# Experts of a two-block transformer: the first product turned round, the weights of the tile's expert copied ahead, the second bias added by VectorE

### What is the reference?

```python
# block 0
h = jax.nn.gelu(jnp.einsum('tc,ech->eth', xt, w1) + b1[:, None, :], approximate=False)
out_all = jnp.einsum('eth,ehc->etc', h, w2) + b2[:, None, :]
out = jnp.take_along_axis(out_all, expert[None, :, None], axis=0)[0]
...
# block 1
for e in range(E):
    h = jax.nn.relu(x_flat @ W1[e] + b1[e])
    y = h @ W2[e] + b2[e]
    out = out + weights[:, e:e + 1] * y
```

### Which lines change?

The first product is computed transposed: six blocks of 128 hidden columns of the weights are the stationary side, and the 128 transposed rows of x move. The result has the hidden units on partitions, so that the activation writes what the second product takes, and the hidden transposes with their PSUM tile and their copy are gone. The expert's first weights are copied for each tile to a tile of their own with fixed addresses, rows 0 to 95 by ScalarE and the other 97 (with the bias) by VectorE, two buffers each. The second bias is loaded into all 128 partitions, and VectorE adds it while it copies the result from PSUM. The PSUM tiles of the transposed x and of y are split into two banks each.

```diff
--- before.py
+++ after.py
@@ -1263,7 +1263,7 @@
             sb0 = lambda n, shape, dt=F32: outer.enter_context(nc.sbuf_tensor(f"{name}_{n}", shape, dt))
             w1 = [sb0(f"w1_{k}", [97, E, F]) for k in range(2)]
             w2 = sb0("w2", [128, E, FC, C])
-            b2 = sb0("b2", [1, E, C])
+            b2 = sb0("b2", [128, E, C])
             pos = [sb0(f"pos{t}", [128, RT], U32) for t in range(TOPK)]
             weight = [sb0(f"weight{t}", [128, RT]) for t in range(TOPK)]
             expert_of = sb0("expert_of", [128, tiles], I32)
@@ -1347,7 +1347,7 @@
                 sp.dma_start(w1[1][CA:CA + 1, :, :], b1_d.rearrange("(a e) f -> a e f", a=1)).then_inc(weights_in, 16)
                 for e in range(E):
                     sp.dma_start(w2[:, e, :, :], w2_d[e].rearrange("(q p) c -> p q c", p=128)).then_inc(weights_in, 16)
-                sp.dma_start(b2[:, :, :], b2_d.rearrange("(a e) c -> a e c", a=1)).then_inc(weights_in, 16)
+                sp.dma_start(b2[:, :, :], b2_d.partition_broadcast(128)).then_inc(weights_in, 16)
                 if TOPK == 2:
 
                     sp.dma_start(sorted_y.rearrange("(t p) c -> p t c", p=128),
@@ -1571,21 +1571,21 @@
             sem = lambda n: self.semaphore(ctx, f"{name}_{n}")
             x_in_buf = [sb(f"x_tile{s}", [128, C]) for s in range(2)]
             xt = [sb(f"xt{s}", [97, 2, 128]) for s in range(2)]
-            hid = [sb(f"hid{s}", [128, F]) for s in range(2)]
-            hidT = sb("hidT", [128, FC, 128])
+            hidT = [sb(f"hidT{s}", [128, FC, 128]) for s in range(2)]
+            w1_now = [[sb(f"w1_now{k}{s}", [97, F]) for s in range(2)] for k in range(2)]
             y = [sb(f"y{s}", [128, C]) for s in range(2)]
             wait_mark = sb("wait_mark", [128, 2, 8])
-            psX, psY = ps("x_turned", [128, 2, 256]), ps("y", [128, 2, 256])
+            psX = [ps(f"x_turned{s}", [128, 512]) for s in range(2)]
+            psY = [ps(f"y{s}", [128, 512]) for s in range(2)]
             psH = [ps(f"hid{s}", [128, 2, 512]) for s in range(2)]
-            psT = ps("hid_turned", [128, 2, 512])
...
+            w1_lower = [sem(f"w1_lower{s}") for s in range(2)]
+            w1_upper = [sem(f"w1_upper{s}") for s in range(2)]
...
-            t_done = [sem(f"t_done{s}") for s in range(2)]
-            t_kept = [sem(f"t_kept{s}") for s in range(2)]
...
@@ -1662,53 +1662,47 @@
             def _(pe):
                 def turn_x(n, s):
                     pe.wait_ge(x_in[s], n * 16 + 16)
+                    pe.wait_ge(x_kept[s], n + 1)
                     for k in range(2):
-                        mm = pe.transpose(psX[0:CA, s, 128 * k:128 * k + 128], x_in_buf[s][:, CA * k:CA * k + CA], self.ident[:, :])
+                        mm = pe.transpose(psX[s][0:CA, 128 * k:128 * k + 128], x_in_buf[s][:, CA * k:CA * k + CA], self.ident[:, :])
                     mm.then_inc(x_turned[s], 1)
 
                 def expert(n, s):
                     return pe.value_load(expert_of[0:1, bass.ds(n * 2 + s, 1)], min_val=0, max_val=E - 1)
 
                 def first_product(n, s):
-                    e = expert(n, s)
-                    pe.wait_ge(x_kept[s], n + 1)
-                    for half in range(2):
+                    pe.wait_ge(w1_lower[s], n + 1)
+                    pe.wait_ge(w1_upper[s], n + 1)
+                    pe.wait_ge(x_kept[s], n + 2)
+                    pe.wait_ge(h_kept[s], n + 1)
+                    for q in range(FC):
                         for k in range(2):
                             r = CA + k
-                            mm = pe.matmul(psH[s][:, half, 0:F // 2], xt[s][0:r, k, :],
-                                           w1[k][0:r, :, :].rearrange("c e f -> c (e f)")[:, bass.ds(e * F + half * (F // 2), F // 2)],
-                                           start=(k == 0), stop=(k == 1))
+                            mm = pe.matmul(psH[s][:, q // 3, 128 * (q % 3):128 * (q % 3) + 128],
+                                           w1_now[k][s][0:r, 128 * q:128 * q + 128],
+                                           xt[s][0:r, k, :], start=(k == 0), stop=(k == 1))
                     mm.then_inc(h_done[s], 1)
-
-                def turn_hidden(n, s):
-                    pe.wait_ge(h_kept[s], n + 1)
-                    for q in range(FC):
-                        mm = pe.transpose(psT[:, q // 3, 128 * (q % 3):128 * (q % 3) + 128], hid[s][:, 128 * q:128 * q + 128],
-                                          self.ident[:, :])
-                    mm.then_inc(t_done[s], 1)
 
                 def second_product(n, s):
                     e = expert(n, s)
-                    pe.wait_ge(y_kept[1 - s], n + 1 + s)
-                    pe.wait_ge(t_kept[s], n + 1)
+                    pe.wait_ge(h_kept[s], n + 2)
+                    pe.wait_ge(y_kept[s], n + 1)
                     for q in range(FC):
-                        pe.matmul(psY[:, s, 0:C], hidT[:, q, :],
-                                  w2[:, :, :, :].rearrange("p e q c -> p (e q c)")[:, bass.ds(e * (FC * C) + q * C, C)],
-                                  start=(q == 0), stop=False)
-                    pe.matmul(psY[:, s, 0:C], self.ones[0:1, 0:128], b2[:, :, :].rearrange("a e c -> a (e c)")[:, bass.ds(e * C, C)],
-                              start=False, stop=True).then_inc(y_done[s], 1)
+                        mm = pe.matmul(psY[s][:, 0:C], hidT[s][:, q, :],
+                                       w2[:, :, :, :].rearrange("p e q c -> p (e q c)")[:, bass.ds(e * (FC * C) + q * C, C)],
+                                       start=(q == 0), stop=(q == FC - 1))
+                    mm.then_inc(y_done[s], 1)
 
                 pe.wait_ge(weights_in, 16 * (4 + E))
                 pe.wait_ge(ones_made, 2)
+                for s in range(2):
+                    pe.sem_inc(y_done[s], 1)
                 turn_x(0, 0)
-                pe.wait_ge(x_kept[0], 1)
                 turn_x(0, 1)
                 first_product(0, 0)
 
                 def step(n, s):
 
-
-                    turn_hidden(n, s)
                     first_product(n + s, 1 - s)
                     turn_x(n + 1, s)
                     second_product(n, s)
@@ -1716,48 +1710,71 @@
                 over_tiles(pe, 0, step, BODY, tiles - 2)
                 for t in range(tiles - 2, tiles):
                     n, s = t // 2, t % 2
-                    turn_hidden(n, s)
                     if t + 1 < tiles:
                         first_product(n + s, 1 - s)
                     second_product(n, s)
 
             @block.scalar
             def _(act):
+                def pick_w1(n, s):
+                    e = act.value_load(expert_of[0:1, bass.ds(n * 2 + s, 1)], min_val=0, max_val=E - 1)
+                    act.activation(w1_now[0][s][0:CA, :], w1[0][0:CA, :, :].rearrange("c e f -> c (e f)")[:, bass.ds(e * F, F)], ACT.Copy)\
+                       .then_inc(w1_lower[s], 1)
+
+                act.wait_ge(weights_in, 16 * (4 + E))
+                for s in range(2):
+                    act.sem_inc(h_kept[s], 1)
+                    pick_w1(0, s)
+
+                def activate(n, s):
+                    act.wait_ge(h_done[s], n + 1)
+                    act.wait_ge(y_done[s], n + 1)
+                    act.activation(hidT[s][:, :, :].rearrange("f (a q) p -> f a (q p)", a=2), psH[s][:, :, 0:F // 2], func)\
+                       .then_inc(h_kept[s], 1)
+
                 def step(n, s):
-                    act.wait_ge(h_done[s], n + 1)
-                    act.activation(hid[s][:, :].rearrange("p (a f) -> p a f", a=2), psH[s][:, :, 0:F // 2], func).then_inc(h_kept[s], 1)
-
-                over_tiles(act, 0, step, tiles // 2, tiles)
+                    activate(n, s)
+                    pick_w1(n + 1, s)
+
+                over_tiles(act, 0, step, BODY, tiles - 2)
+                for t in range(tiles - 2, tiles):
+                    activate(t // 2, t % 2)
 
             @block.vector
             def _(dve):
+                def pick_w1(n, s):
+                    e = dve.value_load(expert_of[0:1, bass.ds(n * 2 + s, 1)], min_val=0, max_val=E - 1)
+                    dve.tensor_copy(w1_now[1][s][0:CB + 1, :], w1[1][0:CB + 1, :, :].rearrange("c e f -> c (e f)")[:, bass.ds(e * F, F)])\
+                       .then_inc(w1_upper[s], 1)
+
                 def keep_x(n, s):
                     dve.wait_ge(x_turned[s], n + 1)
-                    dve.tensor_copy(xt[s][0:CA, :, :], psX[0:CA, s, :].rearrange("c (k p) -> c k p", k=2)).then_inc(x_kept[s], 1)
-
-                def keep_hidden(n, s):
-                    dve.wait_ge(t_done[s], n + 1)
-                    dve.tensor_copy(hidT[:, :, :].rearrange("f (a q) p -> f a (q p)", a=2), psT[:, :, 0:384]).then_inc(t_kept[s], 1)
+                    dve.tensor_copy(xt[s][0:CA, :, :], psX[s][0:CA, 0:256].rearrange("c (k p) -> c k p", k=2)).then_inc(x_kept[s], 1)
 
                 def keep_y(n, s):
```

(15 more changed lines are left out.)

### What does the profiler show before the change?

One profiled execution on the slowest core, in us unless ns is written; L12 is line 12 of the kernel. 1 busy time (PEld: TensorE's weight loads), 2 busy tenths in 40 slices (PEclk: granted clock), 3 DMA queues, 4 the chain that ended last, 5 costly groups with the idle time before them and its releaser, 6 DMA issues. The chain is left out here.

```text
span 2088.6 us, 28681 instructions
## 1 busy us (share of the span) xinstructions
PE 1784.9 (85%) x9483; PEld 1225.3 (59%) x9484; DVE 1029.3 (49%) x2020; ACT 668.1 (32%) x920; POOL 179.7 (9%) x239
## 2 busy tenths in 40 slices
PE   4999699999985599667999999999989619999991
PEld 3887466566555377445555555555556617777770
DVE  6664644464542122235567767866775412222223
ACT  5662222232321122111655655655561201111110
POOL 1000000000002200220000000000000062000045
PEclk9998665797865699857999999999996559999995
DMA  4450000000005111110000000000000951111123
GB/s 115 110 122 0 12 1 0 0 0 0 0 17 143 42 32 32 39 29 0 1 1 0 0 0 0 0 0 0 0 0 0 269 182 55 32 32 34 32 72 90
DMA packets 70370, 78.15 MB, mean 37 GB/s; under 512 B 6836, under 2 KB 59767, under 8 KB 70330
## 3 DMA queue, kind: packets, MB, share of 16 engines
q1 hardware_dynamic: 63420, 64.10, 11.4%
q0 software_dynamic: 6912, 13.58, 2.1%
HBM read 47.87 MB, written 29.79 MB: 37 GB/s over the span
## 5 line engine op out<-in xcount | busy, mean ns | idle before, releaser
L929 PE MATMUL a_ps_ring<-a_kmix,a_q_masked 102*92 102x368 f32 x768 | 253.7, 475 | 14.5 <-ACT a_kmix L1016 8.2
L1678 PE MATMUL ffn_ps_hid<-ffn_w,ffn_xt 96*128 (+1 forms) x632 | 226.5, 501 | 0.5 <-issue 0.5
L1728 ACT ACTIVATE ffn_hid<-ffn_ps_hid 128x768 f32<-128x768 f32 x79 | 64.1, 811 | 456.1 <-PE ffn_ps_hid L1678 456.1
L1089 DVE SCALAR_TENSOR_TENSOR a_mid<-a_maps,a_conv_wide,a_mid 92x368 f32<-92x368 f32 x336 | 200.9, 598 | 11.9
L1046 ACT ACTIVATE a_maps<-a_ps_ring 92x736 f32<-92x736 f32 x192 | 149.8, 780 | 118.0 <-PE a_ps_ring L929 118.0
L929 PEld LDWEIGHTS a_ps_ring<-a_kmix,a_q_masked 102*92 102x92 f32 x768 | 116.8, 159 | 118.4 <-issue 31.1
L1695 PE MATMUL ffn_ps_y<-ffn_w,ffn_hidT 128*128 x948 | 167.2, 326 | 2.5 <-DVE ffn_hidT L1740 2.5
L904 PE MATMUL a_ps_ring<-xT,a_kmixT 96*96 (+3 forms) x512 | 164.9, 474 | 0.0
L1678 PEld LDWEIGHTS ffn_ps_hid<-ffn_w,ffn_xt 96*128 96x128 f32 (+1 forms) x632 | 117.5, 196 | 68.6 <-issue 8.0
L1695 PEld LDWEIGHTS ffn_ps_y<-ffn_w,ffn_hidT 128*128 128x128 f32 x948 | 152.2, 190 | 3.5 <-issue 2.9
L1736 DVE COPY ffn_xt<-ffn_ps_x_turned 96x256 f32<-96x256 f32 x79 | 33.3, 421 | 214.1 <-PE ffn_ps_x_turned L1666 214.1
(11 more groups left out here) (237 smaller groups left out, 2640.5 us busy)
## 6 DMA issues: line engine op xcount, KB each, us to landing
x_half<-in_x SPq DMA_DIRECT2D x16, 1035.0 KB, 6.8
ffn_x_tile<-ffn_sorted_x SPq DMA_DIRECT2D x79, 96.0 KB, 1.9
ffn_sorted_y<-ffn_y SPq DMA_DIRECT2D x79, 96.0 KB, 1.6
ffn_sorted_x<-zeros SPq DMA_DIRECT2D x1, 5088.0 KB, 18.5
ffn_sorted_y<-zeros SPq DMA_DIRECT2D x1, 5088.0 KB, 21.1
ffn_w<-in_L_ffn_W SPq DMA_DIRECT2D x2, 2304.0 KB
ffn_w<-in_L_ffn_W SPq DMA_DIRECT2D x8, 576.0 KB
ffn_sorted_x<-zeros SPq DMA_DIRECT2D x1, 2496.0 KB, 10.3
```

Of the source, the lines that this page charges most:

```text
L929: mm = pe.matmul(ring[job % 2][0:NN, j, 0:O1 * N], qm[:, p // 3, p % 3, b, :], kmix[:, p // 3, b, :, :], start=True, stop=True)
L1089: ins = dve.scalar_tensor_tensor(out=mid[p % 2][:, :, :], in0=m[:, :, o, :], scalar=const(p, W2 + o), in1=mid[p % 2][:, :, :], op0=ALU.mul ...
L1678: mm = pe.matmul(psH[s][:, half, 0:F // 2], xt[s][0:r, k, :], w1[k][0:r, :, :].rearrange("c e f -> c (e f)")[:, bass.ds(e * F + half * (F ...
L1728: act.activation(hid[s][:, :].rearrange("p (a f) -> p a f", a=2), psH[s][:, :, 0:F // 2], func).then_inc(h_kept[s], 1)
```

### How long did it take before?

| | |
|---|---|
| time, median of 3 runs | 2070.62 us (2070.58 to 2086.08) |
| profiled execution, its own time | 2090.36 us |
| profiled execution, span of the core | 2088.6 us |
| TensorE matmuls busy | 1784.9 us, 85% of the span |
| TensorE weight loads busy | 1225.3 us, 59% |
| VectorE busy | 1029.3 us, 49% |
| ScalarE busy | 668.1 us, 32% |
| GpSimd busy | 179.7 us, 9% |

### What was predicted before the run?

TensorE was taken to set the pace in the expert stage. Saving 0.99 us a tile gives 78 us over 79 tiles, plus 5 us at the stages' first tiles: 1987 us, between 1968 and 2012.

### Did it help?

Faster: a run takes 6.0% less time than it did.

| | before | after |
|---|---|---|
| time, runs of the first comparison | 2070.58, 2070.62, 2085.57, 2086.08 us | 1944.59, 1963.42, 1978.79, 1978.97 us |
| span of the profiled execution | 2088.6 us | 1977.2 us |
| two expert stages, from the first x transposes to the end of the last second product | 699.85 to 866.93 and 1711.15 to 2043.62: 167.08 + 332.47, together 499.6 us | 693.41 to 822.76 and 1670.38 to 1931.85: 129.35 + 261.47, together 390.8 us |
| one tile in the steady part | 6.08 us | 4.85 us |

The ratio of the times is 0.9402, with a 95% interval of 0.9289 to 0.9516: on 2070.62 us that is about 1947 us, and on 2078.10 us, the median of the four runs before, 1954 us.

The account below looks back on a forecast made before the run.

Parts of the forecast that it names:

- The first product: Expert stage, TensorE: 24 instructions of 128 columns at 118 ns take 2.83 us a tile, 0.24 more than before.
- a loop of 46 columns: Loop with fresh weights, read at 4.12/48, 86 ns; pace looked set by loads of 92 weight columns, about 120 ns for 128.
- The third number: First product: a third of the old 324 ns per instruction of 384 columns, 108 ns; 118 ns was taken instead.
- The bias: Expert stage, TensorE: removing the bias matmul saves 0.52 us a tile, up to the next transposes.
- The starts and ends: First tiles of each stage, at lower clock, save about twice as much without waiting for an activation: 5 us more.
- The strongest way to the other side: First product: weight loads don't overlap matmuls, 4.7 us for the product, about 2137 us; chance of slower overall 0.05.

### Why was the prediction right in direction and mechanism, and too small?

The main cause of the measured gain is that the change takes TensorE's own work away, on the engine whose instructions fill the expert stages without a gap, at no price elsewhere. The two expert stages fell from 499.6 to 390.8 us, by 108.7 us of a program of 2070.62 us. Six transposes per tile added again to the changed kernel, whose result nothing used, cost 52.0 us in these stages; the second bias put back on TensorE cost 54.9 us. The two together are 106.9 us; no run has both back. The split of the PSUM tiles was put back in no run, but before the change TensorE had no gap in the steady part that it could have closed.

That much was forecast: TensorE sets the pace, a tile loses hidden transposes and bias, the copies on ScalarE and VectorE stay hidden. The forecast was 83 us of gain, 1987 us, in a range from 1968 us; about 1947 us was measured by the ratio, with 1944.59 and 1963.42 us as the runs behind it, so the range missed. With the 108.7 us of the stages alone the time would be 1962 us, which is also below it. The steps that failed are sizes: the price of the first product, the bias without its neighbours, and the starts and ends of the stages. Point by point:

- The first product. The step that failed first: its 24 short instructions were put at 118 ns, 0.24 us more a tile than before, taken from the hidden transposes and from a loop of 46 columns whose pace looked set by its weight loads. They take 111.7 ns, and the product grew by 0.09 us only (2.59 to 2.68 us). Both sources read too high. The 118 ns of the hidden transposes had been read behind the bias matmul; the same six transposes without a bias ahead of them took 0.65 us, 108 ns each. The loop's 86 ns had been taken from its duration, 4.12 us; from its start to the next it is 3.94 us, 82 ns, and the same scaling to 128 weight columns gives 114 ns instead of 120. The third number, 108 ns as a third of the old instruction of 384 columns, was nearer, and was passed over. Over 79 tiles this term is 12 us.
- The bias. It was put at 0.52 us, the distance from its start to the next start. It also lengthened the second product by 0.09 us (2.04 instead of 1.95) and the transposes behind it. With the bias put back alone a tile grew by 0.72 us. The 0.09 us that the sum left out are 7 us over 79 tiles.
- Together a tile was to lose 0.99 us and lost 1.23 us: 19 us over 79 tiles.
- The starts and ends. That the first tiles save about twice as much, and nothing waits for an activation, was right in kind, but put at 5 us for both stages. Measured were 9.7 us at the two starts, and 4.3 us at the two ends, where the last tile had waited 1.24 us for the copy of its transposes. These 14.0 us stand beside 77 full steps; beside 79 tiles of 1.23 us, as the forecast counted, they are 11.5 us, 6.5 more than it had. With the 19 us that is, to 0.2 us, the difference between 83 and 108.7 us. Six transposes put back where TensorE waits for ScalarE's activation brought the old wait back, 0.98 us at each stage's start, and cost 3.4 us more in the two stages than the same transposes before the second product.
- The rest. Between 1962 and about 1947 us lies nothing that the change does in the stages, and the profiles show nothing of it outside them: in the six profiled kernels (before, changed, and the four of the experiments) the span without the expert stages is 1583.5 to 1589.5 us, 1589.0 before and 1586.4 in the changed one. The 1944.59 us are one run: put in order, the four runs of the two kernels differ by 126.0, 107.2, 106.8 and 107.1 us, and the last three are near the 108.7 us of the stages. That run also had the highest mean granted clock over the program, 0.862, against 0.857 at 1963.42 us and 0.845 and 0.848 at 1979 us. That the clock outside the stages makes the 15 us is argued, since no trace of that run was kept. So a part of the distance from the range is chance, in which run came out how. The interval of the ratio, 0.9289 to 0.9516, includes 0.9475, which is 1962 us.
- The strongest way to the other side was that weight loads would not overlap the matmuls: 4.7 us for the first product. It took 2.68 us, so they overlap. But there is no room left: with 64 moving columns, and 128 weight columns as before, an instruction still took 110.6 ns, and the kernel 2248.75 us. At 128 columns loads and matmuls are about equally long.

### What carries over to other kernels?

Where TensorE is the engine that never stands idle, count start to start what each of its instructions takes, also in the instructions before and after one that is to go: with the one-row bias matmul put back, the second product before it and the first product behind it each took 0.10 us longer. Turning a product round so that its result comes out as the next product wants it is worth its own copies on idle engines, as long as no fewer columns move than weight columns are loaded for them. With 64 moving columns behind loads of 128 the loads set the pace here, and the stages took 271 us longer. A bias that costs a matmul of one row is better added in the copy out of PSUM that has to be made anyway, where VectorE has the time, as here (13.74 of 50 us busy).

### What did the runs show of the hardware that was not expected?

- A matmul of one row with 192 float32 columns (two instructions) costs 0.72 us a tile, about twice its columns (0.33 us at the pace of its neighbours): its own weight load and the next one each start only after the load row has stood idle for 0.23 us. Whether the single row is the reason, or something else in this instruction, was not tried.
- Weight loads of 128 float32 columns follow each other at 110.6 ns, about the pace of 128 moving columns (111.7 ns); with 92 weight columns the pace is 82 ns, with 46 moving columns and with one alike.
- With 64 moving columns TensorE was shown as busy for all of 20.00 us, and the granted clock still averaged 0.91 there, against 1.00 in the steady part with 128. Why is open.
